# Real and imaginary part of a convolution: added by VectorE instead of in PSUM

## The diff under test

VectorE adds `vr` to `vi` in a third operation behind the two products, and TensorE multiplies the sum by the diagonal once. `conv_add` waits for the new semaphore `v_done`.

```diff
             def conv_add(t, l):

-                for src, done in ((vr, "vr_done"), (vi, "vi_done")):
-                    pe.wait_ge(s(done, t), l + 1)
-                    last = t_.matmul(residual(t), src[:, t, :], diag[:, l, :], start=False, stop=False,
-                                     skip_group_check=True)
-                last.then_inc(s("conv_added", t), 1)
+                pe.wait_ge(s("v_done", t), l + 1)
+                t_.matmul(residual(t), vi[:, t, :], diag[:, l, :], start=False, stop=False,
+                          skip_group_check=True).then_inc(s("conv_added", t), 1)
...
                 tt(vi[:, t, :], ui[:, t, :], rot[:, 1, l, :], ALU.mult).then_inc(s("vi_done", t), 1)
+                dve.wait_ge(s("vr_done", t), l + 1)
+                dve.wait_ge(s("vi_done", t), l + 1)
+                tt(vi[:, t, :], vi[:, t, :], vr[:, t, :], ALU.add).then_inc(s("v_done", t), 1)
                 if t == 0:
```

More of the change, by code:

```diff
@@ L177, in tower_kernel @@
         ln_stats ln_aggr ln_rstd norm1_done norm2_done turn1_done y_done cy_done sy_done ur_done ui_done
-        vr_done vi_done conv_added turn3_done z_done w1_done hid_done w2_done
+        vr_done vi_done v_done conv_added turn3_done z_done w1_done hid_done w2_done
         norm3_done turned_last hn_copied h1_done h1_copied shift_done xb_done xs_done scale_step qr_done
```

## What the kernel has to compute

```python
y = jax.nn.silu(layernorm(h, l1w, l1b))
y = sconv(y, pr + 1j * pi, lr + 1j * li)
h = h + y * scl
y = layernorm(h, l2w, l2b)
y = jax.nn.silu(jnp.einsum('bld,fd->blf', y, w1) + b1_)
y = jnp.einsum('blf,df->bld', y, w2) + b2_
h = h + y
```

## Baseline

| | before |
|---|---|
| median of 3 runs | 118.5 us (118.05 to 118.91) |
| the profiled execution, its own time | 118.48 us |
| span of its slowest core | 116.4 us |
| TensorE busy | 84.8 us (73%) |
| VectorE busy | 86.9 us (75%) |
| ScalarE busy | 34.9 us (30%) |
| GpSimd busy | 31.6 us (27%) |
| share of VectorE in the chain that ended last | 48% |
| share of TensorE in that chain | 34% |
| mean granted clock of TensorE, this core | 0.963 |

### One profiled run, no edit

One profiled execution on the slowest core, in us unless ns is written; L12 is line 12 of the kernel. 1 busy time (PEld: TensorE's weight loads), 2 busy tenths in 40 slices (PEclk: granted clock), 3 DMA queues, 4 the chain that ended last, 5 costly groups with the idle time before them and its releaser, 6 DMA issues.

```text
span 116.4 us, 1536 instructions; the slowest of 8 cores (111.8 to 116.4 us)
## 1 busy us (share of the span) xinstructions
PE 84.8 (73%) x506; PEld 60.3 (52%) x506; DVE 86.9 (75%) x298; ACT 34.9 (30%) x77; POOL 31.6 (27%) x51
## 2 busy tenths in 40 slices
PE   0399951099659679989999999999874647678530
PEld 0398220076349567968877887886522223233200
DVE  5884169999899666767695686736399999888791
ACT  4257000040040201222404031230557920983200
POOL 4778400030301324742331314221205000000440
PEclk9999999859999985999999999999999999999997
DMA  2589998779899894499999960000000000000054
GB/s 32 142 245 313 294 354 305 187 132 284 194 338 151 167 154 120 52 124 172 169 160 141 149 121 3 6 0 0 0 0 0 0 0 0 6 0 3 0 191 170
DMA packets 5768, 14.20 MB, mean 122 GB/s; under 512 B 1536, under 2 KB 1792, under 8 KB 5376
## 3 DMA queue, kind: packets, MB, share of 16 engines
q0 software_dynamic: 1584, 7.34, 29.1%
q1 hardware_dynamic: 3888, 6.72, 23.8%
q10 hardware_dynamic: 288, 0.04, 0.3%
HBM read 16.16 MB, written 1.05 MB: 148 GB/s over the span
## 4 chain that ended last, share of the span: by engine, by line
DVE 48%; PE 34%; issue 5%; another core or an unknown queue 4%; ACT 3%; POOL 2%; DMA 2%; DVEq 0%
PE psum L551 7%; PE psum L564 6%; PE psum L510 5%; PE psum L528 5%; DVE amax L1072 4%; DVE part L862 4%; PE psum L693 3%; DVE mv L885 2%; DVE st_row L880 2%; DVE part L1066 2%; PE psum L505 2%; DVE st_wide L875 2%; POOL rs L261 2%; DVE part L1062 2%
## 5 line engine op out<-in xcount | busy, mean ns | idle before, releaser
L261 POOL TENSOR_TENSOR rs<-mv,half_exp 128x1 f32<-128x1 f32 x22 | 13.4, 617 | 47.0 <-DVE mv L885 47.0
L564 PE MATMUL psum<-w,hid 128*128 128x128 f32 x64 | 9.9, 285 | 0.0
L510 PE MATMUL psum<-rdiag,n 128*128 128x128 f32 x36 | 8.1, 333 | 2.4 <-DVE rdiag L896 2.2
L551 PE MATMUL psum<-z,w 128*128 128x128 f32 x64 | 9.3, 288 | 0.5 <-ACT z L336 0.4
L336 ACT COPY z<-psum 128x128 f32<-128x128 f32 x8 | 2.1, 265 | 22.5 <-PE psum L510 22.5
L564 PEld LDWEIGHTS psum<-w,hid 128*128 128x128 f32 x64 | 8.2, 191 | 1.3 <-ACT hid L341 1.3
L551 PEld LDWEIGHTS psum<-z,w 128*128 128x128 f32 x64 | 7.7, 191 | 2.0 <-ACT z L336 1.9
L252 POOL DMA_INDIRECT part<-in_tok_table,tok_rows x8 | 7.8, 975 | 3.5 <-issue 1.9
L510 PEld LDWEIGHTS psum<-rdiag,n 128*128 128x128 f32 x36 | 5.8, 202 | 4.1 <-DVE rdiag L896 3.4
L307 POOL TENSOR_TENSOR part<-part,h 128x512 f32<-128x512 f32 x2 | 2.5, 1267 | 19.1 <-DVE part L1137 19.1
L482 PE MATMUL psum<-ident,h 128*128 128x128 f32 x16 | 3.2, 354 | 6.0 <-DVE h L869 6.0
(11 more groups left out here) (160 smaller groups left out, 206.3 us busy)
## 6 DMA issues: line engine op xcount, KB each, us to landing
w<-in_w SPq DMA_DIRECT2D x8, 256.0 KB, 6.0
wg<-in_wg POOLq DMA_DIRECT2D x1, 1024.0 KB, 10.4
wu<-in_wu POOLq DMA_DIRECT2D x1, 1024.0 KB, 16.6
wd<-in_wd POOLq DMA_DIRECT2D x1, 1024.0 KB, 22.9
out<-part SPq DMA_DIRECT2D x4, 256.0 KB, 2.2
win<-in_win SPq DMA_DIRECT2D x1, 512.0 KB
wout<-in_wout SPq DMA_DIRECT2D x1, 512.0 KB, 11.5
inv_g<-in_inv_gate SPq DMA_DIRECT2D x1, 512.0 KB, 10.8
```

The source lines that it names most:

```text
L261: g.tensor_tensor(rs[:, t, :], mv[:, t, 1:2], half_exp[:, 0:1], ALU.pow).then_inc(s("ln_rstd", t), 1)
L510: return t_.matmul(psum[:, bank, 0:P], src[:, t, :], rdiag[:, t, :], start=False, stop=True, skip_group_check=True)
L551: last = t_.matmul(psum[:, BANK_W1 + k // 2, k % 2 * P:(k % 2 + 1) * P], w1[:, l, k * P:(k + 1) * P], z[:, t, :], start=False, stop=True, ...
L564: last = t_.matmul(residual(t), hid[:, t, k * P:(k + 1) * P], w2[:, l, k, :], start=False, stop=(l == LAYERS - 1 and k == KF - 1), skip_gr ...
```

## On the chip

Change in run time: +3.4%.

| | before | changed |
|---|---|---|
| first comparison: median | 118.28 us (117.86 to 118.91, 4 runs) | 122.69 us (121.90 to 123.71, 4 runs) |
| first comparison: ratio | | 1.034, 95% interval 1.019 to 1.049 |
| second comparison, another chip: median | 118.86 us (117.55 to 119.27, 13 runs) | 122.03 us (121.74 to 122.86, 5 runs) |
| second comparison: ratio | | 1.031, 95% interval 1.022 to 1.039 |
| profiled execution, its own time | 118.48 us | 121.90 us |

What follows compares the result with a forecast made beforehand. The prediction took the end of vi, not TensorE's rate, to set the convolutions: five steady ones 1.45 us, the first 0.28, tile 1's first +0.1, tile 0's second -0.2, sum +1.6, so 120.1 us, range 119.3 to 121.0.

Steps and rivals of the forecast that it cites:

- the gap of one wait: Between vi's end and the addition's start: some 0.04 us, the gap that ur shows behind cy.
- What the addition costs in the chain: Between vi and TensorE's weight load: a 0.27 us addition after a 0.04 us gap moves the statistics by 0.30 us.
- What the removed product is worth: One of two diagonal products, run while VectorE was still at vi: its removal takes nothing off the loop.
- The first and second convolutions of the two tiles: The three non-steady convolutions: +0.28 us for tile 0's first, +0.1 for tile 1's first, -0.2 for tile 0's second.
- tile 0's first: The first convolution, also a bare chain like the steady ones: 0.28 us slower.
- tile 1's first: Four passes take 1.08 us at a low clock; half of them repays most of the wait: +0.1 us.
- tile 0's second: Follows directly on other TensorE work, 0.51 us for four passes, data long ready: -0.2 us.
- The way to no loss: TensorE's queue binds; halving the diagonal product saves about 0.2 us in five slots, the addition hides: 117.5 us, chance 5%.

## Looking back

### Why the prediction was wrong

It forecast a slower kernel, +1.6 us (120.1 us, at most 121.0), by the addition standing between VectorE's last product and TensorE. The direction held, and so did the mechanism in six of the eight convolutions; the size was half of the 3.2 us that came in the longer comparison. Two steps failed. The forecast let two of the eight convolutions pay little or even gain, by a mechanism that was not there, and it counted the gap of one wait where the change puts two. The main cause of the loss is that the sum is a new link in the one chain that each convolution is: VectorE products, TensorE, VectorE statistics. Each of the eight convolutions takes 0.37 us more from its start to the next one's, 2.97 us together. What the medians show beyond it (0.2 us in the longer comparison, 1.4 in the first) stays open.

- **What the addition costs in the chain** (forecast: 0.27 us of work and 0.04 of gap, in all 0.30 later): right for the work. With a single wait ahead of the addition, all else as in the changed kernel, the steady slot (from one convolution's start to the next one's) grew from 5.15 to 5.45 us. What failed here is the gap: the diff puts two waits ahead of the addition, and the forecast took the gap of an operation with one. With both waits the gap was 0.11 us and the slot 5.52 us. So the second wait, an instruction of its own on VectorE's queue, costs 0.07 us, 0.56 us over eight convolutions. The Trainium skill, page "VectorE: DVE Perf Modes", section "The DRAIN you can't avoid", tells of eight copies on VectorE that took 13.88 us with a semaphore after each and just as long with one after the last only. No run here makes that comparison; what they show is the price of a second wait ahead of one operation, 0.07 us.
- **What the removed product is worth** (forecast: nothing in the steady slots, since it ran in the shadow of VectorE's vi): right to 0.02 us. With one diagonal product and no addition the slot took 5.13 us instead of 5.15.
- **The first and second convolutions of the two tiles** (forecast: +0.28 for tile 0's first, +0.1 for tile 1's first, because its product ran at a low clock, and -0.2 for tile 0's second, because its data would be long ready): wrong for the last two, and there lies the largest part of the miss. They cost 0.37, 0.37 and 0.38 us. The low clock was a passing stretch on two of eight cores (on the one read, a granted clock of 0.50 from 43.4 to 46.8 us), not a property of that convolution. Even on that core the interval went from 4.76 to 5.08, with the clock at 0.50 in part of it both times. And tile 0's second product was waiting for its data like all others. The forecast read the chain of waits of the kernel before, where that product stands directly behind the up product as a TensorE piece. Its own timeline on the same core shows the order of things:

```profile
46.68 0.97 PEld L551 LDWEIGHTS psum<-z,w 128*128 128x128 f32 x8 [0.65 <-ACT z L336]
...
47.32 0.26 DVE L933 TENSOR_TENSOR vr<-ur,rot 128x128 f32<-128x128 f32 x1
...
47.50 0.28 DVE L935 TENSOR_TENSOR vi<-ui,rot 128x128 f32<-128x128 f32 x1
47.63 0.30 PEld L528 LDWEIGHTS psum<-diag,vr 128*128 128x128 f32 x2
...
47.85 0.30 PEld L528 LDWEIGHTS psum<-diag,vi 128*128 128x128 f32 x2
```

  vr ends at 47.58 and its weights load at 47.63; vi ends at 47.78 and loads at 47.85: the 0.05 and 0.07 us that the steady slots show. The up product (L551) loads weights until just then too (47.65), so these rows alone would leave both readings. Leaving the product of vr out, with no addition, decides it: the interval went only from 5.70 to 5.68 us. Weighed: -0.2 forecast and +0.38 measured is 0.58 us, +0.1 and +0.37 another 0.27, of the 1.34 us that the sum fell short of the 2.97; the second wait in the other six convolutions makes most of the rest.
- **The way to no loss** (forecast at 5%: TensorE's queue binds, and half the product is a gain): it did not come. Leaving half the product out without any addition gained 0.02 us in a steady slot, not 0.2, and that rules it out. VectorE's added work as such is not the cause either: the same addition with nothing reading it left tile 1's steady slots at 5.15 us. It cost 0.8 us over the whole kernel: in three of tile 0's slots, where small carry operations follow it on VectorE, and in tile 1's first.

### What to carry to other kernels

Summing two operands ahead of a matmul pays only if TensorE is what is late. Where the two operands come one after the other from the engine that would add them, accumulation in PSUM hides the first product behind the making of the second, and an addition puts its whole latency into the chain: here 0.30 us with one wait, against 0.02 for the product saved. A piece of a chain of waits that lies on an engine does not prove that the engine's rate binds: look at the timeline whether its operand had long been ready or had ended 0.05 us earlier, and where both fit, take the work away in a run. Count the waits ahead of a new operation too, and let producers on one engine share a semaphore.

### What the runs showed of the hardware

A second semaphore wait ahead of a VectorE operation cost 0.07 us although VectorE itself raises both semaphores, one behind the other: the gap to the producer was 0.11 us with two waits and about 0.04 with one. Operations of VectorE that do not depend on each other start sooner than the length of one suggests: vi started 0.18 us behind vr, which took 0.26. The addition, which needs vi's result, started only after vi's end. So, with its two waits, it moved TensorE's weight load from 0.07 us after vi's end to 55.51 - 55.06 = 0.45 us: 0.38 later, more than its own 0.29.
